# Cross-attention maximum pass: blocks of 125 rows across heads in place of 100 rows per head

## The edit

The maximum pass no longer goes head by head. The 800 rows of a unit are cut in blocks of 125 that run across heads (six whole ones and one of 50), so a unit has 7 x 3 "n" jobs in place of 8 x 3. Row p of block a is token (125 a + p) mod 100, so the mask must be laid out anew: there are four variants, shifted by 0, 25, 50 and 75 rows, and block a uses variant a mod 4. GpSimd makes the 100 rows of the mask as before, and seven transfers in each batch fill the rest of variant 0 (25 rows) and the three others (125 rows each) from them; the first "n" job of a batch waits for all seven. The negated maxima come out as 7 rows of 125 and go into `select` by two transfers, and the extra row of `masked` and `select` moves from 100 to 125, with `select` zeroed in between.

```diff
+MR = 125
+MB = -(-UNIT * S // MR)
+MV = 4
-JOBS1 = ([("q", q, 0) for q in range(UNIT // HC)] + [("n", h, c) for h in range(UNIT) for c in range(NC)] + [("m", 0, 0)])
+JOBS1 = ([("q", q, 0) for q in range(UNIT // HC)] + [("n", k, c) for k in range(MB) for c in range(NC)] + [("m", 0, 0)])
+def mask_spread(b, u):
+    return 16 * 7 * ((b - u) // 2 + 1)
+                pool.memset(core.select[:, :, :, :], 0.0).then_inc(sem("x1_select_ready"), 1)
+                pool.wait_ge(sem("x1_select_ready"), 1)
+        more = sb("x1_masked_more", [MR, MV - 1, 2, T], F16)
+        variants = [core.masked, *(more[:, v, :, :] for v in range(MV - 1))]
-        junk = sb("x1_junk", [S, 2, 512], F16)
-        mx = sb("x1_max", [S, UNIT, NC])
-        negmax = sb("x1_negmax", [S, UNIT], F16)
-        shift = sb("x1_shift", [UNIT, S], F16)
+        junk = sb("x1_junk", [MR, 2, 512], F16)
+        mx = sb("x1_max", [MR, MB, NC])
+        negmax = sb("x1_negmax", [MR, MB], F16)
+        shift = sb("x1_shift", [MB, MR], F16)
                 def shift_rows(n, unit):
                     sp.wait_ge(sem("x1_shift_ready"), 2 * n + unit + 1)
-                    sp.dma_start(select[S:S + SHIFT, unit, :, :].rearrange("r h s -> r (h s)"), shift[:, :]
+                    row, whole = select[MR:MR + SHIFT, unit, :, :].rearrange("r h s -> r (h s)"), UNIT * S // MR
+                    sp.dma_start(row[:, 0:whole * MR], shift[0:whole, :]).then_inc(sem("x1_shift_loaded"), 16)
+                    sp.dma_start(row[:, whole * MR:], shift[whole:MB, 0:UNIT * S - whole * MR]
                                  ).then_inc(sem("x1_shift_loaded"), 16)
+                def spread_mask(b, u):
+                    sp.wait_ge(sem("x1_mask_ready"), b + 1)
+                    for v in range(MV):
+                        to, first = (S, 0) if v == 0 else (0, S // MV * v)
+                        while to < MR:
+                            n = min(S - first, MR - to)
+                            sp.dma_start(variants[v][to:to + n, u, :], masked[first:first + n, u, :]
+                                         ).then_inc(sem(f"x1_mask_spread{u}"), 16)
+                            to, first = to + n, 0
+                spread_mask(0, 0)
                 def batch(b, u):
                     load(b + 2, u)
+                    spread_mask(b + 1, 1 - u)
                     shift_rows(b, 1)
                     shift_rows(b + 1, 0)
# TensorE, job "n"
-                        ins = nc.tensor.matmul(bank[0:S, 0:w], qhigh[:, unit, a * S:(a + 1) * S], chigh[:, u, o:o + w],
+                        r = min(MR, UNIT * S - a * MR)
+                        ins = nc.tensor.matmul(bank[0:r, 0:w], qhigh[:, unit, a * MR:a * MR + r], chigh[:, u, o:o + w],
                                                start=True, stop=True)
# TensorE, job "m"
-                        ins = nc.tensor.matmul(bank[0:UNIT, 0:S], negmax[:, :], core.ident4[:, 0, :],
+                        ins = nc.tensor.matmul(bank[0:MB, 0:MR], negmax[:, :], core.ident16[0:MR, 0:MR],
# VectorE, job "n"
                         if a == 0 and c == 0:
-                            dve.wait_ge(sem("x1_mask_ready"), n + 1)
+                            dve.wait_ge(sem(f"x1_mask_spread{u}"), mask_spread(n, u))
-                        nc.vector.tensor_tensor_reduce(junk[:, scratch, 0:w], bank[0:S, 0:w], masked[0:S, u, o:o + w],
-                                                       1.0, -3.0e38, ALU.add, ALU.max, mx[:, a, c:c + 1]
-                                                       ).then_inc(free, 1)
+                        r = min(MR, UNIT * S - a * MR)
+                        nc.vector.tensor_tensor_reduce(junk[0:r, scratch, 0:w], bank[0:r, 0:w],
+                                                       variants[a % MV][0:r, u, o:o + w], 1.0, -3.0e38, ALU.add, ALU.max,
+                                                       mx[0:r, a, c:c + 1]).then_inc(free, 1)
-        core.masked = core.sb("x1_masked", [S + SHIFT, 2, T], F16)
-        core.select = core.sb("x1_select", [S + SHIFT, 2, UNIT, S], F16)
+        core.masked = core.sb("x1_masked", [MR + SHIFT, 2, T], F16)
+        core.select = core.sb("x1_select", [MR + SHIFT, 2, UNIT, S], F16)
```

More of the change, by code:

```diff
@@ L1220, in shift_rows @@
                     sp.wait_ge(sem("x1_shift_ready"), 2 * n + unit + 1)
-                    sp.dma_start(select[S:S + SHIFT, unit, :, :].rearrange("r h s -> r (h s)"), shift[:, :]
+                    row, whole = select[MR:MR + SHIFT, unit, :, :].rearrange("r h s -> r (h s)"), UNIT * S // MR
+                    sp.dma_start(row[:, 0:whole * MR], shift[0:whole, :]).then_inc(sem("x1_shift_loaded"), 16)
+                    sp.dma_start(row[:, whole * MR:], shift[whole:MB, 0:UNIT * S - whole * MR]
                                  ).then_inc(sem("x1_shift_loaded"), 16)
-                sp.wait_ge(sem("x1_select_ready"), 1)
+                def spread_mask(b, u):
[8 more added lines that the diff above has]
+                spread_mask(0, 0)
+                sp.wait_ge(sem("x1_select_ready"), 2)
                 shift_rows(0, 0)
@@ L1233, in _ @@
                     batch(b, b % 2)
+                spread_mask(NB - 1, 1)
                 shift_rows(NB - 2, 1)
@@ L1305, in _ @@
                 pe.wait_ge(sem("x1_ones_ready"), 1)
-                pe.wait_ge(sem("x1_select_ready"), 1)
+                pe.wait_ge(sem("x1_select_ready"), 2)
                 for k, (kind, a, c) in enumerate(early_jobs):
@@ L1343, in sequence @@
                             if t == 0:
-                                pe.wait_ge(sem("x1_shift_loaded"), 16 * (2 * b + unit + 1))
+                                pe.wait_ge(sem("x1_shift_loaded"), 32 * (2 * b + unit + 1))
                                 pe.wait_ge(sem("x1_low_ready"), early_splits + batch_splits * b + unit_splits * unit)
@@ L1444, in _ @@
                 last_n = [j for j in JOBS1 if j[0] == "n"][-1]
+                nc.vector.memset(mx[:, MB - 1, :], 0.0)
                 def split_values(n, u):
@@ L1484, in job @@
                         if n or unit:
-                            dve.wait_ge(sem("x1_shift_loaded"), 16 * (2 * n + unit))
-                        nc.vector.tensor_copy(shift[:, :], bank[0:UNIT, 0:S]
+                            dve.wait_ge(sem("x1_shift_loaded"), 32 * (2 * n + unit))
+                        nc.vector.tensor_copy(shift[:, :], bank[0:MB, 0:MR]
                                               ).then_inc(sem("x1_shift_ready"), 1)
```

## What the kernel has to compute

```python
def _L1_xattn_ref(query, key, value, mask, Wq, Wk, Wv, Wo):   # query (8,100,128), key = value (8,1444,128)
    q = jnp.einsum('...i,hio->...ho', query, Wq)               # mask (8,100,1444), the same for all heads
    k = jnp.einsum('...i,hio->...ho', key, Wk)
    v = jnp.einsum('...i,hio->...ho', value, Wv)
    scale = 1.0 / np.sqrt(n_seq).astype(np.float32)
    logits = jnp.einsum('...ihj,...khj->...hik', q, k) * scale
    neg_inf = jnp.where(mask, jnp.float32(0.0), -jnp.inf)
    logits = logits + neg_inf[..., None, :, :]
    probs = jax.nn.softmax(logits, axis=-1)
    out = jnp.einsum('...hij,...jhk->...ihk', probs, v)
    out = out.reshape(out.shape[:-2] + (H * DV,))
    return out @ Wo
x = x + jnp.tanh(g_xattn[1]) * _L1_xattn_ref(_layernorm(x), ctx_1024, ctx_1024, mask, ...)
```

## Where the time went without the edit

| | before |
|---|---|
| median of 3 runs | 1322.36 us (1320.95 to 1324.96) |
| the profiled execution's own time | 1321.42 us |
| its span | 1319.3 us |
| PE busy in the span | 1141.8 us (87%) |
| DVE busy | 931.1 us (71%) |
| ACT busy | 695.7 us (53%) |
| POOL busy | 480.9 us (36%) |
| 640 to 1160 us, PE / DVE / ACT / POOL busy | 509.2 / 417.6 / 325.4 / 294.8 of 520 us |
| 640 to 1160 us, granted clock, DMA share | 0.99, 0.03 |
| 500 to 560 us, PE / DVE busy, granted clock | 33.0 / 38.6 of 60 us, 0.69 |
| DMA of the whole span | 68039 packets, 45.00 MB |

### Its profile

One profiled execution on the slowest core, in us unless ns is written; L12 is line 12 of the kernel. 1 busy time (PEld: TensorE's weight loads), 2 busy tenths in 40 slices (PEclk: granted clock), 3 DMA queues, 4 the chain that ended last, 5 costly groups with the idle time before them and its releaser, 6 DMA issues. The chain is left out here.

```text
span 1319.3 us, 24260 instructions
## 1 busy us (share of the span) xinstructions
PE 1141.8 (87%) x9378; PEld 762.4 (58%) x9378; DVE 931.1 (71%) x2072; ACT 695.7 (53%) x914; POOL 480.9 (36%) x306
## 2 busy tenths in 40 slices
PE   2858799999999544799999999999999999988597
PEld 1543555565555333466666766666666666668354
DVE  5856556677553455688778878877778777849666
ACT  1232566666667212266565755666656566650385
POOL 6107222211220100055556555565555556560000
PEclk9987799999999777699999999999999999989699
DMA  6003312233220220100101001010100000002040
GB/s 119 3 2 92 79 48 68 77 90 90 67 67 19 53 49 17 26 2 1 27 2 28 1 3 26 1 28 1 28 1 1 1 1 1 1 1 65 15 150 13
DMA packets 68039, 45.00 MB, mean 34 GB/s; under 512 B 28020, under 2 KB 61260, under 8 KB 67796
## 3 DMA queue, kind: packets, MB, share of 16 engines
q1 hardware_dynamic: 66316, 42.84, 13.0%
q10 hardware_dynamic: 1608, 0.62, 0.2%
HBM read 29.25 MB, written 4.63 MB: 26 GB/s over the span
## 5 line engine op out<-in xcount | busy, mean ns | idle before, releaser
L1265 POOL TENSOR_TENSOR x_sums<-x_sums,x_probs 120x800 f32<-120x800 f32 (+1 forms) x176 | 334.2, 1899 | 237.5 <-DVE x_probs_low L1506 236.8
L1420 ACT ACTIVATE x_probs<-psum,x_boost 120x800 f32<-120x800 f32 (+1 forms) x192 | 178.0, 927 | 237.8 <-PE psum L1356 237.7
L1476 DVE CUSTOM_DVE_ANT_0 x_junk<-psum,x_masked 100x480 f16<-100x480 f32 (+1 forms) x384 | 248.9, 657 | 55.8 <-PE psum L1291 45.4
L1506 DVE TENSOR_TENSOR x_probs_low<-x_probs,x_probs_high 120x800 f16<-120x800 f32 (+1 forms) x192 | 218.5, 1138 | 26.1 <-ACT x_probs_high L1426 22.8
L899 ACT ACTIVATE x_probs<-psum 120x800 f32<-120x800 f32 (+1 forms) x192 | 156.8, 837 | 101.5 <-PE psum L823 94.9
L942 DVE TENSOR_REDUCE x_max<-psum 128x1 f32<-128x480 f32 (+1 forms) x312 | 178.8, 649 | 27.9 <-PE psum L784 26.3
L1426 ACT ACTIVATE x_probs_high<-x_probs 120x800 f16<-120x800 f32 (+1 forms) x192 | 167.1, 870 | 6.2
L1291 PE MATMUL psum<-x_context_high,x_queries_high 128*100 128x480 f16 (+1 forms) x384 | 146.0, 384 | 12.6 <-DVE x_max L1476 11.9
L1320 PE MATMUL psum<-x_probs_high,x_values_high 120*128 120x400 f16 (+1 forms) x384 | 129.0, 336 | 1.6 <-DVE x_probs_low L1506 1.6
L1320 PE MATMUL psum<-x_probs_high,x_values_low 120*128 120x400 f16 (+1 forms) x384 | 127.9, 333 | 0.0
L1320 PE MATMUL psum<-x_probs_low,x_values_high 120*128 120x400 f16 (+1 forms) x384 | 127.8, 333 | 0.0
(11 more groups left out here) (224 smaller groups left out, 1721.5 us busy)
## 6 DMA issues: line engine op xcount, KB each, us to landing
context<-in_ctx SPq DMA_DIRECT2D x16, 480.0 KB
x_keys<-x_keys_high SPq DMA_DIRECT2D x64, 90.2 KB, 2.1
x_expert<-in_L_ffn_w SPq DMA_DIRECT2D x16, 256.0 KB, 5.8
expert_parts<-x_expert_halves SPq DMA_DIRECT2D x8, 512.0 KB, 6.7
expert_weights<-expert_parts SPq DMA_DIRECT2D x8, 512.0 KB, 5.5
context<-in_ctx SPq DMA_DIRECT2D x16, 242.0 KB
x_keys<-x_keys_low SPq DMA_DIRECT2D x32, 90.2 KB, 2.2
router_weight_rows<-router_rows SPq DMA_DIRECT2D x1, 2400.0 KB, 12.2
```

What stands on the lines that cost most here:

```text
L1265: ins = pool.tensor_tensor(dst, dst, src, ALU.add)
L1420: nc.scalar.activation(halves(probs[0:r, s % RING, :], HALF), ps[0:r, 2 * (s % 2):2 * (s % 2) + 2, 0:HALF], ACT.Exp, bias=boost[0:r, 0:1], ...
L1476: nc.vector.tensor_tensor_reduce(junk[:, scratch, 0:w], bank[0:S, 0:w], masked[0:S, u, o:o + w], 1.0, -3.0e38, ALU.add, ALU.max, mx[:, a, ...
L1506: nc.vector.tensor_tensor(plow[0:r, s % HALF_RING, :], probs[0:r, s % RING, :], phigh[0:r, s % HALF_RING, :], ALU.subtract).then_inc(sem(" ...
```

## Expected

The prediction took TensorE, 98% busy in the second cross attention's 16 half batches, as the limit. Its terms, -9 - 1.5 - 2.2 + 4 = -8.7 us, were to turn 1322.4 into 1313.5 us, between 1306 and 1320.

## On the chip

The kernel now needs 0.78% more time.

The changed kernel takes 1334.2 us (median of 6 runs, 1328.06 to 1338.25) against 1323.16 us for the kernel before (6 runs, 1320.95 to 1324.96). The ratio is 1.0078, with a 95% interval of 1.0060 to 1.0097: slower by 0.8%, 11 us. The prediction was 1313.5 us, between 1306 and 1320, faster. One of the ten executions of a later kernel, the one with its last block padded to 125 columns, took 2425.37 us; no trace shows why, and its ratio leaves it out (the median of its other nine is 1318.18 us).

The account below looks back on a forecast made before the run.

Parts of the forecast that it names:

- The 125-row blocks cost no more per product, as columns and not rows set it.: Maximum pass on TensorE: a product of the new blocks was taken to cost the same 0.20 us between starts.
- the sum: Whole kernel: -9 (TensorE products), -1.5 (bank waits), -2.2 (opening reductions), +4 (mask transfers) = -8.7 us.
- the shared queue: Mask transfers share one queue with context loads and shift rows; named as the strongest way to a slower kernel, chance 0.07.
- I give 1.5 us of bank waits back.: Second cross attention's half batches: 1.5 of 11.9 us of TensorE's bank waits saved, as VectorE has fewer reductions.
- Later spreads stay hidden.: Mask transfers after the opening have half a batch, over 30 us, and were to add no time.
- The slower way that the prediction described: Transfers on the shared queue hold up later batches by 3 us each and the opening by 8: 1338 us; slower 0.07.
- The opening, net +1.8 us.: Opening round before the first scores: first reduction 4 us later for the mask transfers, about 2.2 us saved on reductions.
- The 2.2 us given back: Opening round, set by VectorE: three of 24 reductions fewer in 18.7 us, about 2.2 us saved.

## Review

### Why the prediction was wrong

**The main cause.** The changed kernel is slower because its last block of each half has 50 rows, so three of the 21 maximum products of a half have 50 columns of weights, and each of these holds TensorE 0.24 us longer than a wide one. With the last block merely padded with zeros to 125 columns, and all else left as it is, the kernel took 1318.45 us instead of 1334.2, and was faster than the kernel before (ratio 0.9968, 0.9952 to 0.9984); padded to 66 columns it took 1318.01 us. In the traces the loop of the 16 half batches is 10.6 us shorter with 125 columns once the spells of the low clock are taken off (short stretches at 1.2 GHz instead of 2.4, 1.67 us each), and the distances between starts around such a product, 0.26 and 0.32 us with 50 columns, are 0.17 and 0.21 us with 66. These two give 0.20 us; a few hundredths more come in the products right behind, which makes the 0.24 us by the step times. The weight loads of the narrow product and of the next one start with their products, where the other loads around them start 0.17 us ahead, under the product before.

The Trainium skill, "TensorEngine Tiling (Array Packing)", sections "Key Properties" and "When to Use Tiling", says that up to 64 columns on the left-hand side (the weights) is a case for column tiling, and that changing the tiling mode, not just the tile, drains TensorE. The traces agree with that reading at the widths tried (50 pays, 66 and 125 do not); that the narrow product runs in such a mode is not itself shown by a record, so why 50 columns cost more stays open.

**"The 125-row blocks cost no more per product, as columns and not rows set it."** This is the step that failed. It holds for the six whole blocks, 0.20 us from start to start, the same as before. It was taken from the wide products and carried over to the 50-row rest, which costs 0.24 us more. 45 products saved in the loop at 0.205 us are 9.2 us; the 45 narrow ones in it cost 10.6 us more. The saving was all given back, and somewhat more. The trace of the kernel before had a warning. Its product that turns the negated maxima into a row has only 8 columns of weights:

```profile
...
708.75 0.33 PE L1320 MATMUL psum<-x_probs_high,x_values_low 120*128 120x400 f16 x1
...
709.01 0.08 PEld L1295 LDWEIGHTS psum<-identity_heads,x_negmax 100*8 100x8 f16 x1 [0.33 <-issue]
709.01 0.21 PE L1295 MATMUL psum<-identity_heads,x_negmax 100*8 100x100 f16 x1
...
```

It starts 0.26 us after the product before it, with its weight load not ahead of it, just as the products with 50 columns do.

**The shift row was left out of the sum.** The prediction named the shared queue as a danger and did not price the second shift transfer. It starts 0.8 us after the first, and the last job of a half ends so late that the next half's scores wait for it at all seven second-to-first half changes and at the last change inside a batch. With one transfer instead of two the step ahead of a second-to-first change went from 3.01 to 2.38 us and the whole kernel from 1334.2 to 1326.18 us; the kernel before, given two transfers in place of one, took 1326.11 us beside 1323.14. The direct cost is 5.0 us in the loop (eight waits of 0.63 us) and 0.8 us in the opening.

**The two together.** With the last block padded and the shift row in one transfer the kernel took 1308.99 us, ratio to the kernel before 0.9913 (0.9894 to 0.9932). That is in the predicted range of 1306 to 1320 us, near its 1313.5. So the gain that was forecast is there; two details of the cut of 800 rows into seven blocks took it back. That it is 13 us and not the 8.7 of the sum comes from terms that were off on their own, as the next paragraphs show. (The sum itself is off by 0.2 us: 1322.4 - 8.7 is 1313.7.)

**"I give 1.5 us of bank waits back."** The waits for a bank emptied by VectorE fell by 9.3 us for the maximum products (10.8 to 1.5) and rose by 8.0 us for the row sums (2.5 to 10.5), 1.3 us net. The steps show more: the one that holds the sums became 0.58 to 0.60 us shorter, 0.38 to 0.40 us more than its one product fewer explains, at 13 of the 15 half changes, 5.2 us in all. The term was too small.

**"Later spreads stay hidden."** Right. The later batches' mask transfers cost nothing: with those of six batches left out the kernel took 1336.39 us, no less. The slower way that the prediction described, with these transfers holding up each batch for a time of 1338 us, is thus not what happened, though the time came near it.

**The opening, net +1.8 us.** It was forecast to lose 4 us to the mask transfers and to gain 2.2 us by three reductions fewer. From the start of the mask to the first scores it took 29.1 us instead of 25.2, so 3.9 us more. The first reduction started 9.8 us after the mask was ready instead of 5.1, 4.7 us later; it idled 4.27 us for the transfers. The 2.2 us given back was too high by about 0.5 us, as a reduction follows the last every 0.58 us; the second shift transfer adds 0.8 us.

**The loop's account.** In the traces, without the low-clock spells, the loop takes 609.8 us after and 607.8 us before. 45 products fewer are -9.2 us, the shorter waits at the sums -5.2, 45 narrow products +10.6, eight waits for the shift row +5.0; that makes +1.2 of the +2.0 us found. Another 0.65 us is the first step (4.73 us instead of 4.08), into which the low clock of the opening reached further. Three spells more (8 against 5) add 5.0 us.

**What stays open.** The profiled executions differ by 6.6 us, the medians by 11. In the profiles the opening is 3.9 us and the loop 7 us longer, but what lies ahead of the mask is 2.7 us shorter and what follows the loop 1.4 us, for which no cause was looked for. The other five runs of the changed kernel have a lower mean clock (0.924 to 0.932) than the profiled one (0.934), which fits some further spells of 1.67 us each, but none of them was traced. In the profiles the three kernels with 50-column products had 8, 8 and 11 spells in the loop, the five without them 5, 5, 5, 5 and 4. The mean granted clocks of all executions lean the same way: on average 0.928 to 0.930 for the kernels with 50-column products, 0.931 to 0.936 for the others. That narrow products bring spells is likely from this and not shown, since each kernel has one profile.

### What to carry to other kernels

When a pass is cut anew, price the remainder block by itself: on this chip a product of 50 weight columns among wide ones cost 0.24 us more than one of 66 or 125, more than a whole 480-column product, and padding it with zeros was free. Look for a product of like width in the trace you already have: the one of 8 columns showed the 0.26 us before the change was made. Count transfers that something waits for one by one: with two in a row on one queue the second started 0.8 us after the first here, and each wait for both grew by about 0.6 us. And where one engine is 98% busy, measure a product by the distance between starts; the busy time printed did not move although 48 products had gone.

### What the runs showed of the hardware that was not expected

- Around a matmul with 50 columns of weights, single among wide ones, neither its own weight load nor the next one starts ahead under a running product: 0.26 us and 0.32 us between starts instead of 0.17 and 0.21, 0.24 us in all by the step times. 66 columns are free of it; nothing between 50 and 66 was tried.
- TensorE's granted clock falls from 2.4 to 1.2 GHz for a short spell behind some half changes of a loop that is otherwise 98% busy; there the engine, in the changed kernel, waits up to 0.9 us for a bank and runs the row sums, products that stream one column. Each spell costs 1.67 us, and 4 to 11 of them were in the loops that were profiled, 7 to 18 us, where the change moved the kernel by 11 us.
- Seven transfers with 1.16 MB within SBUF, issued one after the other in 6.0 us, held the first reduction until 540.4 us, 9.8 us after the mask was ready (1.4 us after 529.2).
